# One two-layer transformer kernel: GpSimd takes three of four chunk normalizations, VectorE's per-tile operations are reordered, and a quarter of the gram matrix comes from a transpose

**Profile.** The page is one execution under the profiler, slowest core; times in us unless marked ns, Lnnn a source line. Parts: engine busy times, 40 slices in busy tenths (PEclk is TensorE's granted clock), DMA queues, the critical chain, the costliest instruction groups (busy, mean ns, idle before and its releaser), DMA issues. The chain is left out here.

```text
span 1032.5 us, 15961 instructions
## 1 busy us (share of the span) xinstructions
PE 891.9 (86%) x4827; PEld 474.1 (46%) x4828; DVE 641.1 (62%) x1528; ACT 417.6 (40%) x739; POOL 414.4 (40%) x695
## 2 busy tenths in 40 slices
PE   5877795999999999999999767799743898999997
PEld 3532231334444444444443114675311376877886
DVE  5477793998788888888888512757000532444556
ACT  3443142556666666666666544221000102333320
POOL 4222254313544345453544621004775003666750
PEclk9897686999999999999999969969955998999999
DMA  9533854141482215611111212701222003555549
GB/s 335 166 107 116 218 121 147 32 110 37 102 171 98 74 42 115 153 45 50 47 33 49 81 41 94 269 1 52 102 102 72 0 1 96 157 153 153 155 149 356
DMA packets 71393, 113.60 MB, mean 110 GB/s; under 512 B 12054, under 2 KB 55318, under 8 KB 70806
## 3 DMA queue, kind: packets, MB, share of 16 engines
q1 hardware_dynamic: 50774, 57.76, 20.4%
q0 software_dynamic: 16000, 45.70, 13.2%
q10 hardware_dynamic: 4544, 9.21, 2.9%
HBM read 58.19 MB, written 54.15 MB: 109 GB/s over the span
## 5 line engine op out<-in xcount | busy, mean ns | idle before, releaser
L1060 DVE TENSOR_REDUCE part_max<-ps_row 128x1 f32<-128x512 f32 (+3 forms) x560 | 353.8, 671 | 83.6 <-PE ps_row L1214 43.8
L930 ACT ACTIVATE probs<-ps_st 128x1024 f32<-128x1024 f32 (+3 forms) x320 | 278.7, 897 | 228.8 <-PE ps_st L1193 199.7
L1118 PE MATMUL ps_o<-probs,v_all 128*17 128x512 f32 (+3 forms) x1280 | 153.2, 551 | 18.4 <-issue 7.6
L1214 PE MATMUL ps_row<-ks,qs 96*128 96x512 bf16 (+3 forms) x320 | 112.1, 384 | 29.1 <-DVE part_max L1060 25.1
L1214 PE MATMUL ps_row<-xt_ks,qs 96*128 96x512 bf16 (+3 forms) x320 | 103.1, 350 | 1.0 <-DVE part_max L1060 0.5
L813 POOL TENSOR_SCALAR_AFFINE_SELECT probs<-probs 128x256 f32<-128x256 f32 x128 | 51.6, 411 | 123.5 <-ACT probs L930 122.2
L1445 POOL DMA_INDIRECT yd<-moe_ys,moe_home x79 | 78.3, 991 | 43.9 <-issue 28.0
L1193 PE MATMUL ps_st<-qs,ks 99*128 99x512 bf16 (+3 forms) x320 | 89.3, 361 | 3.1 <-DMA qs<-max_parts 3.0
L1193 PE MATMUL ps_st<-qs,xt_ks 99*128 99x512 bf16 (+3 forms) x320 | 85.7, 358 | 2.0 <-ACT probs L930 1.8
L1214 PEld LDWEIGHTS ps_row<-ks,qs 96*128 96x128 bf16 x320 | 32.3, 101 | 113.8 <-DVE part_max L1060 69.7
L1475 PE MATMUL moe_ps_h<-w,moe_xs_t 128*128 x316 | 83.4, 387 | 0.1
(11 more groups left out here) (266 smaller groups left out, 1348.5 us busy)
## 6 DMA issues: line engine op xcount, KB each, us to landing
moe_xs<-xd SPq DMA_DIRECT2D x79, 129.0 KB
xd<-zeros SPq DMA_DIRECT2D x4, 2064.0 KB
qk_parts<-probs SPq DMA_DIRECT2D x16, 384.0 KB, 3.6
qs<-qk_parts SPq DMA_DIRECT2D x96, 64.0 KB, 2.5
moe_xs<-xd POOLq DMA_DIRECT2D x47, 128.0 KB, 2.4
yd<-moe_ys POOLq DMA_DIRECT2D x47, 128.0 KB, 2.1
xd<-zeros POOLq DMA_DIRECT2D x2, 2048.0 KB, 15.5
moe_w<-in_w ACTq DMA_DIRECT2D x2, 2048.0 KB, 20.8
```

Source lines behind the costliest of these rows:

```text
L930: act.activation(probs[:, at % NPB, :, off:CH], ps_st[at % 2][:, :, off:CH], ACT.Exp, scale=HD ** -0.5).then_inc(exp_done, 1)
L1060: dve.tensor_reduce(part_max[reduced % 2][:, h:h + k, i, j:j + 1], bank[:, 0:k * w].rearrange("p (h w) -> p h w", h=k), AX_X, ALU.max).the ...
L1118: mm = pe.matmul(ps_o[32 * q:32 * q + HD + 1, off:CH], m.v_all[:, k, g * HG + q, :], probs[:, (at + q // 2) % NPB, q % 2, off:CH], start=F ...
L1214: mm = pe.matmul(cols, qs[c][0:KROWS, h, i * P:(i + 1) * P], ks[g % 2][0:KROWS, h, j * CH:j * CH + w], start=True, stop=(j < c))
```

**Timings so far.**

| | us |
|---|---|
| median of 3 runs | 1030.16 (1029.88 to 1033.45) |
| the profiled execution's own time | 1034.42 |
| its span | 1032.5 |
| first work of the stage on TensorE, from the span's start | 635.66 |
| last normalization ends | 684.6 |
| logits read by VectorE | 691.04 |
| first indirect DMA of the dispatch | 708.05 |

**Computes.**

```python
xn = _layernorm(x)
x = x + causal_attention(xn, w_qkv, w_o) + _L0_ffn_ref(xn, ...)   # 16 heads of 16; the einsum with w_o ends it
xn = _layernorm(x)                       # (x - mean) / sqrt(var + 1e-5)
x = x + _L1_attn_ref(xn, W, b) + _L1_ffn_ref(xn, ...)

def _L1_attn_ref(x, W, b):
    q, k, v = jnp.split(x @ W + b, 3, axis=-1)
    qn = q / norm(q, axis=1); kn = k / norm(k, axis=1)      # norms over the tokens
    kv = jnp.sum(kn * v, axis=1, keepdims=True)
    return qn * kv
# the kernel gets both norms and kv from the gram matrix xn^T xn

def _L1_ffn_ref(x, ...):
    probs = softmax(xt @ w_router); top_w, top_i = top_k(probs, 4)
    moe_out = sum over the 4 chosen of 16 experts of (silu(xt @ we1) * (xt @ we3)) @ we2, weighted
    shared = silu(xt @ ws1) * (xt @ ws3) @ ws2
    return shared / 5 + moe_out * 4 / 5
```

**Patch.** GpSimd normalizes chunks 0 to 2, told by a new semaphore (`rstd_ready`) once VectorE has their inverse deviation; VectorE keeps the last chunk. In VectorE's loop the reciprocal of tile i, the addition to x of tile i-2, the division of tile i, the aggregation of tile i-3 and the statistics of tile i-2 now follow each other in this order. ScalarE's copies of the turned tiles and its square roots are placed anew to match. The second row block of the gram matrix is computed without its first 128 columns; these are filled from the transpose of the first block's columns 128 to 255, by one more TensorE transpose and one more ScalarE copy between units of the shared expert.

```diff
--- before.py
+++ after.py
@@ -1513,6 +1513,7 @@
 ON_PE = 8
 TAIL_FIRST = 10
 BEFORE_NORMS = 13
+MIRROR_AT = 2
 GRAM_FIRST = 8
 
 
@@ -1568,12 +1569,13 @@
         tail_done, tail_added = l.sem("e_tail_done"), l.sem("e_tail_added")
         w_in, b_in, s_in = l.sem("e_w_in"), l.sem("e_b_in"), l.sem("e_s_in")
         std_wanted, std_ready, step_sem = l.sem("e_std_wanted"), l.sem("e_std_ready"), l.sem("e_dve")
-        ones_ready = l.sem("e_ones_ready")
+        ones_ready, rstd_ready = l.sem("e_ones_ready"), l.sem("e_rstd_ready")
         xn_ready, t_done, xt_ready, l_done = l.sem("e_xn_ready"), l.sem("e_t_done"), l.sem("e_xt_ready"), l.sem("e_l_done")
         logit_ready, exp_ready = l.sem("e_logit_ready"), l.sem("e_exp_ready")
         masks_ready, ranks_ready, slots_ready = l.sem("e_masks_ready"), l.sem("e_ranks_ready"), l.sem("e_slots_ready")
         dispatched = m.dispatched
         gram_done, gram_copied = l.sem("e_gram_done"), l.sem("e_gram_copied")
+        gram_turned, gram_mirrored = l.sem("e_gram_turned"), l.sem("e_gram_mirrored")
         gw_done, prod_ready, norms_done = l.sem("e_gw_done"), l.sem("e_prod_ready"), l.sem("e_norms_done")
         norms_read = l.sem("e_norms_read")
         square_ready, root_ready = l.sem("e_square_ready"), l.sem("e_root_ready")
@@ -1602,6 +1604,12 @@
             step = Steps(pool, pool_sem)
             pool.memset(xn[:, :, D:DP], 1.0).then_inc(ones_ready, 1)
             pool.iota(home[:, :, :], [[1, TOP1], [TOP1 * P, T]], base=YRING * P, channel_multiplier=TOP1).then_inc(home_ready, 1)
+            for c in range(C - 1):
+                pool.wait_ge(rstd_ready, c + 1)
+                for i in range(c * TC, (c + 1) * TC):
+                    normalized(pool, step, m.x, xn, stat, i)
+                step.sync()
+                pool.sem_inc(xn_ready, 1)
             pool.wait_ge(m.cleared[1], 16 * -(-NT1 // CLEAR))
             for k in range(TOP1):
                 pool.wait_ge(slots_ready, k + 1)
@@ -1637,24 +1645,26 @@
                     if i >= 2:
                         act.wait_ge(w_done, i - 1)
                     act.copy(heads_t[:, i % 2, :, :], ps_back[i % 2]).then_inc(back_copied, 1)
-                if i and i % TC == 0:
-
-                    c = i // TC - 1
-                    if c:
-                        copy_turned(c - 1, range(2))
-                    root_of(c)
-                    if c:
-                        copy_turned(c - 1, range(2, TC))
+                if i % TC == 0 and 2 * TC <= i < T:
+                    copy_turned(i // TC - 2, range(TC))
+                if i % TC == 1 and i > TC:
+                    root_of(i // TC - 1)
+            copy_turned(C - 2, range(2))
+            root_of(C - 1)
+            copy_turned(C - 2, range(2, TC))
             copy_turned(C - 1, range(TC))
             act.wait_ge(logit_ready, 1)
             act.activation(scores[:, :, :], scores[:, :, :], ACT.Exp).then_inc(exp_ready, 1)
             act.wait_ge(gram_done, 1)
             for k in range(KH):
-                act.copy(gram[:, k, :], ps_g[k]).then_inc(gram_copied, 1)
+                act.copy(gram[:, k, k * P:DP], ps_g[k][:, k * P:DP]).then_inc(gram_copied, 1)
             for n in range(len(units)):
                 if n == BEFORE_NORMS:
                     act.wait_ge(square_ready, 1)
                     act.activation(root[:, :], square[:, :], ACT.Sqrt).then_inc(root_ready, 1)
+                if n == MIRROR_AT + 2:
+                    act.wait_ge(gram_turned, 1)
+                    act.copy(gram[:, 1, 0:P], ps_g[1][:, 0:P]).then_inc(gram_mirrored, 1)
                 act.wait_ge(a_done, n + 1)
                 if n >= 2:
                     act.wait_ge(hid_ready, n - 1)
@@ -1663,46 +1673,52 @@
         @block.vector
         def _(dve):
             step = Steps(dve, step_sem)
-            def normalize(i):
+            def denominators(i):
 
                 dve.wait_ge(turned, i + 1)
+                dve.reciprocal(rec[:, i % 2, :], by_head(i)[:, :, HD]).then_inc(rec_ready, 1)
+
+            def by_head(i):
+                return ps_turn[i % 2].rearrange("p g (h w) -> p (g h) w", w=32)
+
+            def divide(i):
+
                 if i >= 2:
                     dve.wait_ge(back, i - 1)
-                    dve.wait_ge(heads_ready, i - 1)
-                by_head = ps_turn[i % 2].rearrange("p g (h w) -> p (g h) w", w=32)
-                dve.reciprocal(rec[:, i % 2, :], by_head[:, :, HD]).then_inc(rec_ready, 1)
                 dve.wait_ge(rec_ready, i + 1)
-                dve.tensor_tensor(heads[:, i % 2, :, :], by_head[:, :, 0:HD],
+                dve.tensor_tensor(heads[:, i % 2, :, :], by_head(i)[:, :, 0:HD],
                                   rec[:, i % 2, :].unsqueeze(2).to_broadcast([P, NH, HD]),
                                   ALU.mult).then_inc(heads_ready, 1)
 
-            for i in range(T + 2):
+            for i in range(T + 3):
+                j = i - 2
                 if i < T:
-                    normalize(i)
-                if i >= 2:
-                    dve.wait_ge(w_done, i - 1)
-                    dve.tensor_tensor(m.x[:, i - 2, :], ps_w, m.x[:, i - 2, :], ALU.add).then_inc(added, 1)
-
-                    dve.wait_ge(added, i - 1)
-                    step.then(dve.bn_stats(stat["bn"][:, i - 2, :], m.x[:, i - 2, :]))
-                    step.then(dve.bn_aggr(stat["mv"][:, i - 2, :], stat["bn"][:, i - 2, :]))
-                    if (i - 1) % TC == 0:
-                        cs = slice(i - 1 - TC, i - 1)
+                    if i >= 2:
+                        dve.wait_ge(heads_ready, i - 1)
+                    denominators(i)
+                if 0 <= j < T:
+                    dve.wait_ge(w_done, j + 1)
+                    dve.tensor_tensor(m.x[:, j, :], ps_w, m.x[:, j, :], ALU.add).then_inc(added, 1)
+                if i < T:
+                    divide(i)
+                if j >= 1:
+                    step.sync()
+                    step(dve.bn_aggr(stat["mv"][:, j - 1, :], stat["bn"][:, j - 1, :]))
+                    if j % TC == 0:
+                        cs = slice(j - TC, j)
+                        step.sync()
                         dve.tensor_scalar(stat["var"][:, cs], stat["mv"][:, cs, 1], EPS, None,
                                           ALU.add).then_inc(std_wanted, 1)
-
-                if i >= TC + 2 and (i - 2) % TC == 0:
-                    inverse_deviation(dve, step, stat, (i - 2) // TC - 1, std_wanted, std_ready)
-                if i >= TC + 2 and (i - 2) % TC < 2:
-                    first = (i - 2) // TC * TC - TC + (i - 2) % TC * 2
-                    normalized(dve, step, m.x, xn, stat, first)
-                    normalized(dve, step, m.x, xn, stat, first + 1)
-                    if first % TC:
-                        step.sync()
-                        dve.sem_inc(xn_ready, 1)
+                if 0 <= j < T:
+                    dve.wait_ge(added, j + 1)
+                    step(dve.bn_stats(stat["bn"][:, j, :], m.x[:, j, :]))
+                if j > TC and j % TC == 1:
+                    inverse_deviation(dve, step, stat, j // TC - 1, std_wanted, std_ready)
+                    dve.sem_inc(rstd_ready, 1)
             inverse_deviation(dve, step, stat, C - 1, std_wanted, std_ready)
             for i in range(T - TC, T):
                 normalized(dve, step, m.x, xn, stat, i)
+            dve.wait_ge(xn_ready, C - 1)
             step.sync()
             dve.sem_inc(xn_ready, 1)
 
@@ -1837,7 +1853,7 @@
             turn_and_score(C - 1)
             for i in range(T):
                 for k in range(KH):
-                    mm = pe.matmul(ps_g[k], xn[:, i, k * P:(k + 1) * P], xn[:, i, 0:DP],
+                    mm = pe.matmul(ps_g[k][:, k * P:DP], xn[:, i, k * P:(k + 1) * P], xn[:, i, k * P:DP],
                                    start=(i == 0), stop=(i == T - 1))
                 if i == GRAM_FIRST:
                     route_ranks(pe, r, masks_ready).then_inc(ranks_ready, 1)
@@ -1861,9 +1877,13 @@
 
             for n in range(BEFORE_NORMS):
                 shared(n)
+                if n == MIRROR_AT:
+                    pe.wait_ge(gram_copied, KH)
+                    pe.transpose(ps_g[1][:, 0:P], gram[:, 0, P:D], m.ident[:, :]).then_inc(gram_turned, 1)
 
             pe.wait_ge(hid_ready, BEFORE_NORMS)
             pe.wait_ge(gram_copied, 2 * KH)
+            pe.wait_ge(gram_mirrored, 1)
             for k in range(KH):
                 for j in range(KH):
                     mm = pe.matmul(ps_t[k][:, :], gram[:, j, k * P:(k + 1) * P], w[:, j, 0:2 * D],
```

**After the run.** The edit cost 2.0% of the run time.

The changed kernel took 1052.24 us (median of 10 runs, 1046.38 to 1054.04), the kernel before 1030.02 us (10 runs in the same comparison, 1024.63 to 1034.92). The ratio is 1.0203 with a 95% interval of 1.0173 to 1.0233: 2% slower. The profiled execution of the changed kernel took 1048.79 us with a span of 1047.1 us.

What follows compares the result with a forecast made beforehand. Everything up to the dispatch at 708 us was taken as one chain, with VectorE pacing the loop before. Loop about the same or +1, GpSimd +6, gram matrix -1.3, clock +1 to +2: about +7, so 1037 us, range 1026 to 1045.

Steps and rivals of the forecast that it cites:

- The loop without GpSimd: Projection loop: 39.2 us from first to last projection stay about the same or grow by some 1 us, before GpSimd.
- The slower tiles: Projection loop: the closed loop takes 2.3 us a tile, 0.55 more than before, +6.6 us over twelve tiles.
- the normalizing that VectorE sheds: Projection loop: it held up TensorE by about 2.65 us in each of three chunks, so shedding it gives -8 us.
- GpSimd's term: Normalizing in the loop: four tiles take 4.3 us, about 2 us later than TensorE wants each chunk, +6 in all.
- The clock: TensorE's last projections: more time at the lower clock level, with TensorE busy about 70% of the loop, +1 to +2 us.
- The passage of the delay to the end: Behind the logits: no term of its own; everything up to the dispatch at 708 us was taken as one chain.
- 1.3 us for the gram matrix: Smaller gram matrix: some 3.5 us off TensorE, 2.2 of them ahead of masks it waits for, so -1.3 us.
- The way to the other side: Loop to logits: GpSimd hides, TensorE keeps 2.4 GHz, about 6 us back plus the gram's 1.3, 1024 us; faster had 0.18.

**Why the prediction was right in direction and wrong in size.**

The main cause, shown: GpSimd gives each of three chunks to TensorE too late. It needs 1.22 us for a tile where VectorE needs 0.41, so 4.85 us for a chunk, and TensorE stands idle for 2.77 us at the first chunk, 2.65 at the second and 3.33 at the third; in the 7.7 and 7.8 us behind the first two gaps its granted clock has a mean of 0.61 and 0.62, where it was 1.00 before the change. The stretch from the first projection to the logits grew from 51.83 to 64.46 us, 11.94 of these 12.63 us at the three places where a chunk is turned. When VectorE normalized all chunks, with its new order and the gram change kept, the kernel took 0.9986 times the time of the kernel before (0.9951 to 1.0022). When TensorE turned two of the three chunks two tiles later, with GpSimd's work and VectorE's order left as they were, the kernel took 1.0012 times the time of the kernel before (0.9973 to 1.0051). When the kernel before was made to wait for an equal piece of GpSimd's work, with no other part of the change, it took 1.0231 times (1.0171 to 1.0291), and the changed kernel itself 1.0203 times (1.0173 to 1.0233).

Point by point:

- Direction and mechanism. The forecast was slower by 7 us, at 1037 us with a range of 1026 to 1045. The time was 1052.24 us, outside it. GpSimd's lateness was among the terms, and it was the right one to fear; what it costs, and what follows from it, was put too low.
- The loop without GpSimd. The addition ahead of the division closes a loop of projection, addition, division and turn back, which was forecast at 2.3 us a tile and took 2.15: each of its four steps was a little shorter, the projection most (1.03 us for 1.13). The slower tiles and the normalizing that VectorE sheds were forecast to cancel, so that the 39.2 us from the first to the last projection would stay about the same or grow by some 1 us. That was right: with VectorE normalizing in the new order they were 39.35 us, against 39.17 before.
- GpSimd's term, the first step that failed in size. It was put at 4.3 us for a chunk and 2 us of waiting for each, +6 in all. A chunk took 4.85 us, and the idle times ahead of the turns were 2.77, 2.65 and 3.33 us by the trace, 8.75 in all. Moreover the idle time is not all of the loss, as the next point says: the three places cost 11.94 us.
- The clock, the second. It was forecast as a mild tax of 1 to 2 us, from TensorE being busy 70% of the loop. The trace shows the other thing. In the loop itself the clock stayed at 2.4 GHz (1.00 from 644.0 to 651.5 us, with TensorE busy 6.06 of 7.50 us), and the last projection, at the lower level before, took 1.13 us for 2.08. It was behind the 2.8 us gap, with 0.03 us busy in it, that the mean fell to 0.61. When the gap was filled with matmuls whose results nobody uses, the clock stayed at 1.00 and the scores took 1.86 us instead of 3.15. By an estimate from that kernel the clock's share is 1.93 of the 4.76 us lost at the first chunk, so about 4 us at the first two chunks.
- The passage of the delay to the end, the third, and the largest by the profiles. It wasn't put as a term at all but taken as one to one, less 1.3 us for the gram matrix. The gram change alone gave a ratio of 1.0005 (0.9969 to 1.004), so the 1.3 us don't show. Behind the logits the profiles of the changed kernel are 2.48 us longer up to the experts' stage and 4.09 us longer from there on: +6.57 where -1.3 was forecast, 7.9 of the 12 us by which the profiles' 19.2 us exceed the forecast's 7. The four kernels with GpSimd's lag in the loop (the change, the change with the division first again, the change with the wait filled, the kernel before with the lag alone) have 177.8 to 179.7 us from the experts' first load to the end. The four others (the kernel before, the gram change alone, VectorE normalizing, the turns two tiles later) have 174.8 to 176.2. So this part goes with the lag, but each figure is of one execution, and why stages that far behind should take longer, with the same instructions, isn't shown; it stays open.
- The way to the other side, 1024 us if GpSimd were hidden, had its condition right. With chunks 0 and 1 turned two tiles later it was hidden in the loop, and the time was that of the kernel before. The 6 us that were forecast on top of that didn't come: the third chunk still made TensorE wait, the clock was at a mean of 0.58 behind it, and of the gain in the stretch, 2.69 us, the time shows nothing.

The sum of what was measured: +12.63 in the stretch, +2.48 and +4.09 behind it, 19.2 us, against 22.2 between the medians. The difference of 3 us lies within what the executions of one kernel differ by (1024.63 to 1034.92 us for the kernel before).

The Trainium skill, page GPSIMD Engine Reference, section Engine selection, advises VectorE for elementwise work on a tile and calls GpSimd about two times slower for operations with two inputs, and roughly at line rate for those with one. The trace agrees on which engine to take, and differs on the size: this operation has one tensor input, with two scalars of each partition, and took 1.22 us against 0.41 for one, and 4.85 against 1.38 for four in a row, a factor of 3.5; the measurement decides. The Trainium skill, page Perfetto Trace Analysis, section Optimizing Scalar/DVE Operations, warns that GpSimd and VectorE share an SBUF read port, so that moving work between the two might not help. For the operations that ran side by side here no such contention shows: during GpSimd's work VectorE's statistics took 0.40 us (650.15 us in the changed kernel), and 0.43 in the kernel before with GpSimd idle. VectorE did no normalizing at those times, so for that pair no run here shows it.

**What to carry to other kernels.**

Work that is moved to a slower, idle engine must be priced by when its result is wanted, and not by what the fast engine sheds: compare the time at which the consumer arrives with the time at which the slow engine will be done, and move the consumer if they don't meet. Here moving TensorE's two steps by two tiles made a 2% loss vanish with the slow engine kept. And an idle time ahead of TensorE can cost more than its own length: where the clock falls behind it, add what the following work takes longer, an estimated 1.9 us for a gap of 2.8 us here.

**What the hardware showed that I had not expected.**

- A loop in which TensorE was busy about 80% of the time (6.06 of 7.50 us) kept the clock at 2.4 GHz; one idle time of 2.77 us was followed by a busy stretch at a mean of 0.61 (7.46 of 7.70 us busy). In the kernel before with the lag added, the 9.0 us behind the gap of 2.75 us ran at 0.50 throughout, with TensorE busy 8.88 of them.
- The length of an idle time alone didn't decide whether the clock fell. In the kernel before, TensorE was idle for 1.52 us and soon after for 0.85 us while VectorE normalized chunk 0, and the clock stayed at 1.00 from 648 to 656 us. With the turns two tiles later it was idle for 1.28 us ahead of chunk 2, and the clock, still at 1.00 until 673 us, was at 0.50 from 674 us on. What made the difference isn't shown.
- GpSimd took 1209 to 1237 ns for a tile in all twelve cases, and 4.85, 4.82 and 4.83 us for the three chunks, the last of them with VectorE busy only 1.27 of 3.30 us: slow, but steady, so that its lateness can be worked out ahead.
- Where VectorE normalized too, its new order made a tile slower (2.15 for 1.76 us) and the loop no longer (39.35 for 39.17 us): the slack that it left on VectorE took in most of the normalizing, which had held TensorE up for 0.85 to 1.95 us at a time before. The stretch came out shorter (49.98 for 51.83 us) because the clock stayed at its upper level for chunk 2's scores.
